# First gate product and variance ahead of the first score tile, last value rows in the norms' bank, residual bias in four pieces on later slots

**Profiler page.** How to read it: one execution, slowest core, us unless ns; L and a number is a source line. 1 busy time by engine, 2 the same in 40 slices (tenths; PEclk the granted TensorE clock), 3 DMA queues, 4 the chain that set the end, 5 groups by cost and what they waited for, 6 DMA issues and landing times.

```text
span 368.7 us, 9651 instructions
## 1 busy us (share of the span) xinstructions
PE 322.0 (87%) x3080; PEld 174.7 (47%) x3080; DVE 330.4 (90%) x1421; ACT 253.4 (69%) x388; POOL 248.3 (67%) x531
## 2 busy tenths in 40 slices
PE   3998896985889898989898989898989899899885
PEld 2454562342445454544444545454545445455453
DVE  6599988689989999999999999999999999999971
ACT  3699976868675766667676666767676675757681
POOL 6288885904876767685858677676767677777820
PEclk9999997897899999999999999999999999999999
DMA  4765666009440312233322405060504050000100
GB/s 123 195 166 139 180 169 185 24 26 109 60 73 29 60 38 67 63 43 71 34 71 35 93 11 103 3 101 4 103 2 101 19 88 18 3 18 3 31 3 28
DMA packets 45887, 24.82 MB, mean 67 GB/s; under 512 B 5452, under 2 KB 45708, under 8 KB 45836
## 3 DMA queue, kind: packets, MB, share of 16 engines
q1 hardware_dynamic: 45836, 24.20, 31.1%
HBM read 15.54 MB, written 8.39 MB: 65 GB/s over the span
## 4 chain that ended last, share of the span: by engine, by line
PE 59%; DVE 23%; ACT 9%; issue 7%; POOL 1%; POOLq 0%; ACTq 0%; DVEq 0%
PE bank L648 12%; DVE negm L958 9%; PE bank L674 9%; PE bank L667 8%; PE SI L591 7%; PE SJ L628 6%; DVE r_sb L1023 6%; PE SJ L733 2%; PE bank L698 2%; ACT s_sb L392 2%; PE bank L699 2%; PE bank L700 2%; ACT Eb L425 1%; PE bank L604 1%; PE SI L519 1%
## 5 line engine op out<-in xcount | busy, mean ns | idle before, releaser
L958 DVE TENSOR_REDUCE negm<-SI 128x4 f32<-128x1024 f32 x128 | 153.9, 1214 | 3.9 <-PE SI L591 3.7
L425 ACT ACTIVATE Eb<-SJ 128x1024 f32<-128x1024 f32 x117 | 119.3, 1020 | 29.8 <-PE SJ L628 29.8
L1246 POOL TENSOR_TENSOR prod<-r_sb,a 128x1024 f32<-128x1024 f32 x28 | 53.6, 1914 | 25.6 <-issue 24.8
L648 PE MATMUL bank<-Eb,vhat 128*18 128x256 f32 x1024 | 68.7, 386 | 0.9 <-ACT Osb L456 0.9
L591 PE MATMUL SI<-KS,QS 48*128 48x256 bf16 x512 | 51.1, 278 | 15.9 <-DVE negm L958 14.9
L628 PE MATMUL SJ<-QS,KS 50*128 50x256 bf16 x484 | 48.3, 278 | 6.9 <-ACT Eb L425 6.9
L1003 DVE MAX8 top<-s_sb 128x8 f32<-128x32 f32 x480 | 47.3, 176 | 0.4 <-ACT s_sb L392 0.4
L591 PEld LDWEIGHTS SI<-KS,QS 48*128 48x128 bf16 x512 | 18.0, 96 | 54.5 <-issue 43.3
L1023 DVE MATCH_REPLACE8 r_sb<-top,s_sb 128x36 f32<-128x36 f32 x240 | 40.4, 180 | 0.0
L648 PEld LDWEIGHTS bank<-Eb,vhat 128*18 128x18 f32 x1024 | 24.1, 97 | 26.9 <-issue 13.7
L674 PE MATMUL bank<-cst,prod 128*128 128x128 f32 x240 | 32.4, 278 | 3.3 <-ACT s_sb L392 3.0
(11 more groups left out here) (207 smaller groups left out, 617.5 us busy)
## 6 DMA issues: line engine op xcount, KB each, us to landing
qk_parts<-parts SPq DMA_DIRECT2D x48, 128.0 KB, 2.4
QS<-qk_parts SPq DMA_DIRECT2D x32, 96.0 KB
KS<-qk_parts SPq DMA_DIRECT2D x32, 96.0 KB
x_sb<-L_attn_x SPq DMA_DIRECT2D x8, 256.0 KB, 4.0
QS<-qk_parts SPq DMA_DIRECT2D x32, 64.0 KB
KS<-qk_parts SPq DMA_DIRECT2D x32, 64.0 KB
out<-ysb SPq DMA_DIRECT2D x16, 128.0 KB, 3.1
QS<-qk_parts SPq DMA_DIRECT2D x32, 32.0 KB
```

What stands on the lines that cost most here:

```text
L425: A(Eb[:, n % 4, :], SJ[:, :], ACT.Exp).then_inc(s["ex"], 1)
L648: last = mm(psO[32 * c:32 * c + 2 * VC, (q % 2) * S:(q % 2 + 1) * S], vhat[:, v0:v0 + 2 * VC], Eb[:, (2 * g + c // 2) % 4, e0:e0 + S], sta ...
L958: V.tensor_reduce(negm[:, bb % 2, :, :, pr].rearrange("p t e -> p e t"), SI[slot % 2][:, :].rearrange("p (e t j) -> p e t j", e=2, j=S), a ...
L1246: TT(prod[:, t, :, :, :], r_sb[:, hs, 0:NK].unsqueeze(2).to_broadcast([P, FH, TOP, NK]), a0[:, hs, :].unsqueeze(3).to_broadcast([P, FH, TO ...
```

**Timings so far.**

| what | value |
|---|---|
| median of 3 runs | 372.46 us (370.74 to 373.56) |
| the profiled execution: its time, its span | 370.48 us, 368.7 us |
| TensorE busy | 322.0 us, 87% |
| VectorE busy | 330.4 us, 90% |
| ScalarE busy | 253.4 us, 69% |
| GpSimd busy | 248.3 us, 67% |
| chain that ended last | TensorE 59%, VectorE 23%, ScalarE 9%, issue 7% |

**Reference program.**

```
xn = layernorm(x)                                    # 16 x 256 x 128
# attention: 16 heads of 8, bo is the bias that the change moves
q = xn @ Wq + bq; latent = xn @ Wl + bl
k = latent @ Wk + bk; v = latent @ Wv + bv
out_a = softmax(q k^T / sqrt(8)) v @ Wo + bo
# experts: 8 heads of 32 features
f = (xn @ fWq + fbq).reshape(..., 8, 32)
f = (f - mean(f)) / sqrt(var(f) + eps) * gamma + beta   # batch norm over all tokens and heads
q0, q1 = l2norm(f[..., :16]), l2norm(f[..., 16:])
s0, s1 = q0 @ l2norm(key0)^T, q1 @ l2norm(key1)^T       # 32 keys each
# top 4 of each, 16 sums, softmax: weights w of 16 experts
out_e = sum_k up[idx_k] * w_k * gelu(down[idx_k] . xn)
result = x + out_a + out_e
```

**Patch.** The turned down matrix (downT) is made before the last chunk's projections, in the bank psO. The last value rows go to psO instead of SI[1], so the second score tile no longer waits for them. Mean and variance go to psM. The first gate product and the variance stand ahead of the first score tile, and the second gate product in slot 0. ScalarE takes the square root of the variance before the copy of the last k, and rounds the second parts of the last chunk two slots later. GpSimd's last residues wait until the scale and shift (bn) are done. The second pair of norms goes to psM, the key product moves from slot 3 to 2 and its expansion (kblk) from slot 4 to 3. The bias on x is added by GpSimd in slots 8, 9, 21 and 29 instead of 4 to 7.

```diff
...
         psO, psM = bank[0][:, :], bank[1][:, :]
         psX = [psO, SI[1][:, 512:1024]]
+
+        def value_bank(c):
+
+            return psV if c < NC - 1 else psX[0]
         psQ, psK, psV = SJ[:, 0:512], SJ[:, 512:1024], SI[1][:, 0:512]
         psW = psQ
         psF = [SI[0][:, 0:512], SI[0][:, 512:1024], psM]
-        psN = psO
+        psN = [psO[:, 0:P], psM[:, 0:P], psO[:, 2 * P:3 * P], psO[:, 3 * P:4 * P]]
+        psB = psM
         psG = [SJ[:, 0:512], SJ[:, 512:1024]]
         psS = [SI[0][:, 0:512], SI[0][:, 512:1024]]
         psT, psC, psP = SI[0][:, 0:S], SI[1][:, 0:512], SI[0][:, 512:512 + S]
         psY = SJ[:, :].rearrange("p (t z) -> p t z", t=2)[:, :, 0:D]
         FILTER = 2
+        BIAS_SLOTS = (8, 9, 21, 29)
         names = (
...
                 if c == 4:
                     act.wait_ge(s["kn2"], 1)
                     A(keys_n[:, :, 1], keys_n[:, :, 0], ACT.Sqrt).then_inc(s["kn3"], 1)
+            act.wait_ge(s["dT"], 1)
+            A(downT[:, :], psX[0][:, 0:E], ACT.Copy).then_inc(s["downT"], 1)
             features(NC - 1, 0)
             features(NC - 1, 1)
             first_part(NC - 1, 0)
-            first_part(NC - 1, 1)
-            act.wait_ge(s["dT"], 1)
-            A(downT[:, :], psX[1][:, 0:E], ACT.Copy).then_inc(s["downT"], 1)
             act.wait_ge(s["bc"], 1)
             A(bnv[:, 6:7], bnv[:, 5:6], ACT.Sqrt).then_inc(s["bd"], 1)
+            first_part(NC - 1, 1)
             for slot in range(NSLOT):
                 k = slot % 8
...
                         act.wait_ge(s["n2"], c - 1)
                     A(sq[c % 2], fqT[:, :, c * CH:(c + 1) * CH], ACT.Square,
                       bias=bnv[:, 8:9], scale=bnv[:, 7:8]).then_inc(s["sq"], 1)
-                    if c == 0:
+                    if c == 2:
                         second_part(NC - 1, 0)
                         second_part(NC - 1, 1)
                     act.wait_ge(s["g"], c + 1)
...
             def project_v(c):
                 xc = xnT[:, c * CH:(c + 1) * CH]
-                if c >= 1:
+                if c == NC - 1:
+                    pe.wait_ge(s["downT"], 1)
+                elif c >= 1:
                     pe.wait_ge(s["v_ev"], c)
                 for t in range(TC):
-                    last = mm(psV[:, t * P:(t + 1) * P], xc[:, t * P:(t + 1) * P], wkv[:, 1, :], start=True, stop=True)
+                    last = mm(value_bank(c)[:, t * P:(t + 1) * P], xc[:, t * P:(t + 1) * P], wkv[:, 1, :], start=True, stop=True)
                 last.then_inc(s["v"], 1)
             def turn_x(c):
...
             def bn_mean():
                 pe.wait_ge(s["ba"], 1)
+                pe.wait_ge(s["f_ev"], 2 * NC)
                 for r in range(2):
-                    last = mm(psX[0][:, 0:1], avg, fmv[:, r, 0:1], start=(r == 0), stop=(r == 1))
+                    last = mm(psB[:, 0:1], avg, fmv[:, r, 0:1], start=(r == 0), stop=(r == 1))
                 last.then_inc(s["ba"], 1)
             def bn_variance():
                 pe.wait_ge(s["bb"], 1)
                 for r in range(2):
-                    last = mm(psX[0][:, 2:3], avg, bnv[:, 2 + r:3 + r], start=(r == 0), stop=(r == 1))
+                    last = mm(psB[:, 2:3], avg, bnv[:, 2 + r:3 + r], start=(r == 0), stop=(r == 1))
                 last.then_inc(s["bb"], 1)
             for c in range(NC - 1):
...
                 project_f(c)
                 turn_x(c + 1)
                 project_v(c)
+            pe.wait_ge(s["w2"], NW2)
+            mm(psX[0][:, 0:E], down_sb[:, :], ident, start=True, stop=True).then_inc(s["dT"], 1)
             pe.wait_ge(s["xnT"], NC)
             project_f(NC - 1)
             project_qk(NC - 1)
             project_v(NC - 1)
             bn_mean()
-            pe.wait_ge(s["w2"], NW2)
-            mm(psX[1][:, 0:E], down_sb[:, :], ident, start=True, stop=True).then_inc(s["dT"], 1)
+            pe.wait_ge(s["q_ev"], NC)
+            mm(psG[0], downT[:, :], xnT[:, 0:CH], start=True, stop=True).then_inc(s["g"], 1)
+            bn_variance()
             def si(n):
...
                 if n == 0:
                     pe.wait_ge(s["f_ev"], 2 * NC)
                 elif n == 1:
-                    pe.wait_ge(s["v_ev"], NC)
-                    pe.wait_ge(s["downT"], 1)
+                    pe.wait_ge(s["v_ev"], NC - 1)
                 else:
                     pe.wait_ge(s["mx"], n - 1)
                 for t in range(BT):
...
             def norms(c):
                 pe.wait_ge(s["sq"], c + 1)
-                if c >= 2 and c % 2 == 0:
-                    pe.wait_ge(s["n2c"], c // 2)
+                if c == 0:
+                    pe.wait_ge(s["v_ev"], NC)
+                elif c == 2:
+                    pe.wait_ge(s["kblk"], 1)
+                elif c >= 4 and c % 2 == 0:
+                    pe.wait_ge(s["n2c"], 1 if c == 4 else c // 2)
                 for r in range(2):
                     at = C_GRP + 120 - G * (c % 2) - 8 * r
                     for j in range(TC):
-                        last = mm(psN[32 * j:32 * j + 32, (c // 2) * P:(c // 2 + 1) * P], cst[:, at:at + 32],
+                        last = mm(psN[c // 2][32 * j:32 * j + 32, :], cst[:, at:at + 32],
                                   sq[c % 2][:, r, j * P:(j + 1) * P], start=(c % 2 + r == 0), stop=(c % 2 + r == 2),
                                   tile_position=(0, 32 * j), skip_group_check=True)
                 last.then_inc(s["n2"], 1)
...
             si(0)
             for slot in range(NSLOT):
                 k = slot % 8
-                if slot == 0:
-                    bn_variance()
                 if slot == FILTER + NC + 1:
                     pe.wait_ge(s["n2s"], 1)
                     for t in range(NC // 2):
-                        last = turn(psN[:, t * P:(t + 1) * P], rn_t[:, t * P:(t + 1) * P], ident)
+                        last = turn(psO[:, t * P:(t + 1) * P], rn_t[:, t * P:(t + 1) * P], ident)
                     last.then_inc(s["rnT"], 1)
                 n = slot - LAG
                 if n >= 0:
...
                     si(slot + 1)
                 if FILTER <= slot < FILTER + NC:
                     norms(slot - FILTER)
-                c = slot
-                if c < NC:
+                c = slot + 1 if slot == 0 else slot
+                if slot != 1 and c < NC:
                     if c >= 2:
                         pe.wait_ge(s["g_ev"], c - 1)
                     else:
-                        pe.wait_ge(s["q_ev"], NC)
                         pe.wait_ge(s["k_ev"], NC)
-                        pe.wait_ge(s["downT"], 1)
                     mm(psG[c % 2], downT[:, :], xnT[:, c * CH:(c + 1) * CH], start=True, stop=True).then_inc(s["g"], 1)
-                if slot == 3:
+                if slot == 2:
+                    pe.wait_ge(s["bn"], 1)
                     pe.wait_ge(s["krep"], 1)
                     mm(psM[:, 0:NK], keys_rep[:, :, :, :].rearrange("k h a d -> k (h a d)"), cst[0:NK, 0:NK],
                        start=True, stop=True).then_inc(s["kmm"], 1)
...
                     turn_heads(b, psM)
                 b = (slot - LAG - 12) // 8
                 if k == 7 and 0 <= b < B:
-                    if b == 0:
-                        pe.wait_ge(s["xb"], 4)
+                    if b % 4 == 0:
+                        pe.wait_ge(s["xb"], b // 4 + 1)
                     finish(b)
             pe.wait_ge(s["mx"], NSLOT - 1)
...
                 dve.wait_ge(s["v"], c + 1)
                 if c == 0:
                     dve.wait_ge(s["vone"], 2)
-                V.tensor_copy(v_tiles(c, c + 1)[:, :, 0:DH], psV.rearrange("p (n v) -> p n v", v=DH)).then_inc(s["v_ev"], 1)
+                V.tensor_copy(v_tiles(c, c + 1)[:, :, 0:DH], value_bank(c).rearrange("p (n v) -> p n v", v=DH)).then_inc(s["v_ev"], 1)
             def moments(c):
                 dve.wait_ge(s_x[c], 16)
...
             def bn_shift():
                 dve.wait_ge(s["ba"], 2)
-                chain(V.tensor_copy(bnv[:, 4:5], psX[0][:, 0:1]))
+                chain(V.tensor_copy(bnv[:, 4:5], psB[:, 0:1]))
                 chain(V.tensor_scalar(bnv[:, 10:12], fmv[:, :, 0], bnv[:, 4:5], None, ALU.subtract))
                 chain(V.tensor_tensor(bnv[:, 12:14], bnv[:, 10:12], bnv[:, 10:12], ALU.mult))
                 V.tensor_tensor(bnv[:, 2:4], bnv[:, 12:14], fmv[:, :, 1], ALU.add).then_inc(s["bb"], 1)
...
             def bn_deviation():
                 dve.wait_ge(s["bb"], 2)
-                V.tensor_scalar(bnv[:, 5:6], psX[0][:, 2:3], BN_EPS, None, ALU.add).then_inc(s["bc"], 1)
+                V.tensor_scalar(bnv[:, 5:6], psB[:, 2:3], BN_EPS, None, ALU.add).then_inc(s["bc"], 1)
             def bn_scale():
...
             def inverse_squares(i):
                 dve.wait_ge(s["n2"], 2 * i + 2)
-                V.tensor_scalar(rn_t[:, i * P:(i + 1) * P], psN[:, i * P:(i + 1) * P], NORM_EPS ** 2, None, ALU.max)\
```

(15 more changed lines are left out.)

**After the run.** New time over old: 0.9916, so faster.

The changed kernel took 368.99 us (median of 12 runs, 367.37 to 369.64), the kernel before beside it 370.98 us (369.10 to 373.68). The ratio is 0.9916 (0.9888 to 0.9944).

What follows compares the result with a forecast made beforehand. TensorE was taken to pace the gate slots, so that every microsecond saved moves all later slots. The sum was 372.46 - 1.4 - 1.6 + 1.5 = 371.0 us, 8 times in 10 between 367.8 and 373.5 us.

Steps and rivals of the forecast that it cites:

- shorter chain: End of the head stage: two tiny VectorE operations of 1.16 and 0.76 us fall to near 0.25 us each, 1.4 us saved.
- cheaper gate slots: Gate slots: fewer waits, gate products done earlier, key expansion off the path, partly lost to a slower ScalarE; 1.6 us saved.
- two late pieces of the bias: Slots 21 and 29: 2.3 us pieces on GpSimd make the split maxima about 1.0 us late; 1.5 us lost for both.
- GpSimd's residues beside small VectorE operations: End of the head stage: two tiny VectorE operations took 1.16 and 0.76 us while GpSimd ran residues, which now wait.
- some of that low stretch may go: Early gate slots: with fuller gaps, part of the stretch at granted clock 0.50 may go; counted within the 1.6 us.
- some of this is caught up: Slots 21 and 29: part of the delay of about 1.0 us in each is regained, so 1.5 us for both.

**Why the time came out as predicted, and where the sum was off.**

The forecast was 371.0 us, a small gain, as a sum of a shorter chain (1.4 us), cheaper gate slots (1.6 us) and a cost for two late pieces of the bias (1.5 us). The kernel took 368.99 us, ratio 0.9916. The direction held and the time lay in the range, but each term was too small, and one term was missing. Below, a lead is how much sooner than in the kernel before ScalarE starts its copy of the turned row maxima, which it does once for each batch of 8 slots. In the profiled executions the lead was 4.87 us at the first of these marks (78.83 before, 73.96 us after) and 0.95 us at the last.

**The main cause of the gain is TensorE's clock where the head stage ends and the slots begin.** Before, TensorE waited on the chain of mean and variance there (2.78 us busy of the 5 us from 55 us on), and the granted clock was then 0.50 for 6.9 us. The change puts a gate product and the second score tile into the waits and shortens the chain (3.98 us busy), and the clock stays at 1.00. Three runs bear on it. With GpSimd's last residues not held back, the changed kernel fell to 0.50 for 10 us and took 372.01 us, no better than before (ratio 1.0003). With two products, results unread, put into the waits of that same kernel, the clock stayed at 1.00 and it took 369.35 us. And the kernel before with three such products had the clock at 1.00 and reached the first mark 2.30 us sooner, of which 1.79 us were won behind the first row maximum. The clock alone is not the whole gain, though: that last kernel took 370.26 us, ratio 0.9975 (0.9936 to 1.0014), which is not clear of the noise. The Trainium skill (TensorE: Matmul & The Clock Gate, What's actually happening) has the clock at one of two levels, 1.2 and 2.4 GHz, and idling puts the engine on the lower one. The windows show 1.00 and 0.50 and mixtures of the two, and here waits of 1.25 and 0.97 us with short work between them came ahead of the fall.

**The chain (forecast 1.4 us).** From the copy of the mean to the first row maximum it took 4.61 us before and 2.82 us after, 1.79 us less. Without the hold on the residues it took 3.81 us: 0.80 us come from the order (variance ahead of the score tile, square root ahead of a copy), 0.99 us from the hold. The reason given, GpSimd's residues beside small VectorE operations, was right: an operation on two columns, started 0.01 us behind a residue of 1.15 us, took 1.16 us, against 0.16 us alone. But the second operation (0.76 us before) did not need the hold: without it, it took 0.16 us too, as the new order brought it 0.07 us ahead of its residue. That is 0.60 of the 0.80 us. The Trainium skill has this as a lock (SBUF — State Buffer, SBUF: two separate sides): a VectorE operation with two inputs in SBUF and a GpSimd one take the same pair of ports, and the later one waits for the whole of the earlier. The trace agrees: before the change the two operations (1.16 and 0.76 us) ended 0.02 and 0.01 us behind the residues beside which they had started. The head itself ended 0.29 us later (copy of the mean at 55.54 against 55.25 us), with the copy of the turned down matrix now ahead of the last features; but this start differs by as much between executions with the same head (55.21 us with the residues not held), so the cause of the 0.29 us is not shown. The net is 1.50 us.

**The gate slots (forecast 1.6 us).** From the first row maximum to the first mark it took 18.97 us before and 15.60 us after, 3.37 us less. In the kernel before with its waits filled it took 17.18 us, so the clock gives 1.79 us and the new order (gate products moved ahead, the second norms in their own bank, the keys expanded a slot sooner) the other 1.58 us. These shares hold for the old order first. In the new order the clock is worth 3.69 us (19.29 us with the residues not held, 15.60 us once the waits were filled), and with the clock fallen the new order took even longer than the old one, 19.29 against 18.97 us: its gain shows only at the full clock. The step that failed is the size of the clock's part: it was named ("some of that low stretch may go"), but priced inside 1.6 us that the order alone takes up. How the 1.58 us divide among the parts of the order was not tried.

**The pieces of the bias (forecast 1.5 us).** They cost 2.4 us. In the kernel before, moving the bias alone made two batches of slots 18.82 and 18.83 us long instead of 17.61 us, 1.2 us for each late piece (ratio 1.0072). With the two pieces in slots 10 and 11 of the changed kernel, where GpSimd waited over 3 us each, its lead no longer fell there (3.71, 3.52, 3.53 us at the marks of batches 2 to 4) and it took 367.03 us (4 runs), ratio 0.9834. The wait itself was read rightly, about 1.0 us late forecast and 1.15 us found. What failed was "some of this is caught up": none was.

**The missing term.** Between the first and the second batch of slots 1.24 us of the lead are lost. There the clock is at 0.50 for 10.2 us after, and for 6.8 us before. The same 10.2 us, and the same 19.84 us between those marks, turn up in the kernel before with its waits at the end of the head filled, which has nothing else of the change. So these two kernels kept their clock at the first place and lost part of it at the next. This is no rule: the changed kernel with residues not held and its waits filled kept the clock at the first place too, and had 6.8 us at the second. That the longer stretch is what costs the 1.24 us is argued from seven kernels: 19.84 and 19.85 us between the marks with 10.2 us low (three kernels), 18.61 to 18.68 us with 6.8 us (three). The kernel just named took 19.08 us with 6.8 us low, so something else has a part. The changed kernel's own runs point the same way: 4 with a mean clock of 0.990 took 367.44 us, 8 with 0.985 or 0.986 took 369.30 us. By these mean clocks and a span of 368 us I estimate 3 to 4 us more at the low level, for 1.9 us of time; only a run of the second kind was profiled, with the 10.2 us in it. A kernel with these waits filled as well had the clock at 1.00 throughout, but 8.3 us of filler on the path, so the price of the stretch by itself stays open.

**The sum.** 4.87 - 1.24 - 0.2 - 2.4 = 1.0 us is what the two profiled executions differ by (0.95 us). The 0.2 us are lost between the second and third batch in the kernel with the bias in idle slots too. Against the forecast the gains were 1.9 us larger and the losses 2.3 us larger, so part of the agreement is luck. So is the base: the forecast started from 372.46 us, the median of three runs; the same kernel had 370.98 us over 12 runs, and the same terms would then give 369.5 us.

**The rest of the ratio.** The means of the 12 runs on each side, 371.55 and 368.63 us, are 2.92 us apart, about 2 us more than the profiled executions. 1.2 us of that are 5 runs of the kernel before at 372.5 to 373.7 us, beside 7 with a mean of 370.32 us. The clocks of these 12 are not on record, but in the 25 later ones such times always came with a mean clock of 0.968. Another 0.9 us are the changed kernel's: its mean is that much under its profiled execution, by the runs at 0.990 above all. No run of the changed kernel was under 0.985. The kernel before with its waits at the end of the head filled had no run under 0.982; the one with only its bias moved had 7 of 10 at 0.966 to 0.967. So the lower group did not go with the bias. That it goes with the waits at the end of the head is not shown: the changed kernel with residues not held had them too, and none of its 10 runs was under 0.976. Where in the span the runs at 0.968 lost their clock was not seen, as the profile of before is of the other group. The Trainium skill says (TensorE: Matmul & The Clock Gate, What's actually happening) that the moment at which the clock changes differs between runs of one kernel; two groups for one kernel fit that, though no trace here shows both.

**What to carry to other kernels.**

Price a wait of TensorE with what it does to the clock behind it, not with its own length: here 0.66 us more on a chain cost 4.35 us at the next mark. Put work that has to be done anyway into such waits, and look at every run's mean clock, since one profile may show only the better group, as before, or the worse one, as after. When work moves to an engine "with room", find a place where that engine waits for longer than the work takes and where nothing that others want stands right behind it; follow one mark per round through both traces to see at once where a lead is won and lost.

**What the runs showed of the hardware.**

- The clock fell to 0.50 without any long wait: in the kernel before it fell at 60.0 us, and the waits of TensorE in the 5 us ahead of that were 1.25 and 0.97 us, with short work between them.
- Where a low stretch was missing at the first place, it was mostly longer at the second: 6.9 and 6.8 us before, none and 10.2 us after, none and 10.2 us in the kernel before with its waits filled. The exception is the changed kernel with residues not held and waits filled: none and 6.8 us.
- A 128 x 2 operation of VectorE with both inputs in SBUF waited out a GpSimd operation on 128 x 512: 1.16 us against 0.16 us. It works the other way too: GpSimd's split of the maxima took 0.61 us instead of 0.25 us beside a VectorE operation on 128 x 512 that had started 0.18 us earlier.
